# A two-layer decoder step on eight cores: the first layer by row tiles, its first tile's normalisations beneath the second tile's head pairs, and wider value products in the first attention

**Profile.** One profiled execution on the slowest core, in us unless ns is written; L12 is line 12 of the kernel. 1 busy time (PEld: TensorE's weight loads), 2 busy tenths in 40 slices (PEclk: granted clock), 3 DMA queues, 4 the chain that ended last, 5 costly groups with the idle time before them and its releaser, 6 DMA issues.

```text
span 175.5 us, 2420 instructions; the slowest of 8 cores (174.1 to 175.5 us)
## 1 busy us (share of the span) xinstructions
PE 164.9 (94%) x777; PEld 125.3 (71%) x777; DVE 122.7 (70%) x292; ACT 93.6 (53%) x260; POOL 80.7 (46%) x74
## 2 busy tenths in 40 slices
PE   6999989999999999999999999999999999999950
PEld 2375879989997734775788888888888888784410
DVE  4198977958741799786779996779496755206693
ACT  2028849738711673506527555564959678911411
POOL 6833991593794000570000558299998651600000
PEclk9998888888876888888888888888888888888875
DMA  5898999910077970000000000000000000000000
GB/s 125 223 229 190 274 331 296 315 40 0 0 118 165 210 225 3 0 0 0 2 0 0 4 0 0 0 4 4 0 0 0 0 0 0 4 0 0 0 2 30
DMA packets 9548, 12.26 MB, mean 70 GB/s; under 512 B 1048, under 2 KB 7872, under 8 KB 9280
## 3 DMA queue, kind: packets, MB, share of 16 engines
q1 hardware_dynamic: 9392, 11.98, 25.7%
q10 hardware_dynamic: 144, 0.13, 0.2%
HBM read 11.95 MB, written 0.16 MB: 69 GB/s over the span
## 4 chain that ended last, share of the span: by engine, by line
PE 76%; DVE 15%; DMA 3%; ACT 2%; issue 1%; SPq 1%; DVEq 0%
PE sc L360 29%; PE work L360 22%; PE ov L360 12%; PE tp L364 10%; DMA first<-in_w_qk 3%; PE tp L360 3%; DVE wide L1044 1%; DVE qk_rot L1034 1%; PE tp L529 1%; DVE stats L995 1%; DVE turn L1027 1%; DVE turn L1022 1%; SPq L317 1%; ACT wide L728 1%; DVE stats L1178 0%
## 5 line engine op out<-in xcount | busy, mean ns | idle before, releaser
L1610 POOL TENSOR_TENSOR drive<-drive,wide 128x512 f32<-128x512 f32 x8 | 10.2, 1273 | 34.6 <-DVE drive L1123 34.6
L856 ACT ACTIVATE probs<-sc,neg_max 128x256 f32<-128x256 f32 x32 | 14.9, 470 | 19.4 <-DVE neg_max L1394 19.4
L360 PE MATMUL sc<-second,first 128*128 128x256 f32 x64 | 21.9, 455 | 0.0
L360 PE MATMUL sc<-w_o,inner 128*128 128x256 f32 x64 | 19.4, 437 | 0.0
L1603 POOL TENSOR_TENSOR drive<-du,wide 128x1024 f32<-128x1024 f32 x8 | 18.8, 2358 | 0.5
L1394 DVE TENSOR_REDUCE neg_max<-sc 128x2 f32<-128x512 f32 x16 | 11.0, 685 | 10.1 <-PE sc L360 10.1
L360 PE MATMUL work<-x3T,w_q 128*128 128x256 f32 x64 | 18.0, 436 | 0.0
L360 PE MATMUL ov<-first,v 128*128 128x256 f32 x56 | 17.1, 436 | 0.0
L360 PEld LDWEIGHTS work<-x3T,w_q 128*128 128x128 f32 x64 | 14.2, 223 | 2.6
L360 PE MATMUL work<-zeros 128*128 128x512 bf16 x46 | 14.2, 469 | 1.7 <-DVE zeros L1411 1.7
L360 PEld LDWEIGHTS sc<-second,first 128*128 128x128 f32 x64 | 12.6, 222 | 4.5 <-issue 2.5
(11 more groups left out here) (260 smaller groups left out, 361.3 us busy)
## 6 DMA issues: line engine op xcount, KB each, us to landing
w_q<-in_w_q SPq DMA_DIRECT2D x1, 2048.0 KB, 13.4
w_o<-in_w_o SPq DMA_DIRECT2D x1, 2048.0 KB, 19.2
wide<-rows_scratch SPq DMA_DIRECT2D x4, 512.0 KB, 11.3
wide<-rows_scratch SPq DMA_DIRECT2D x4, 256.0 KB, 12.1
first<-in_w_qk SPq DMA_DIRECT2D x2, 256.0 KB, 4.4
w_f<-in_w_f SPq DMA_DIRECT2D x2, 256.0 KB, 7.0
w_k<-in_w_k SPq DMA_DIRECT2D x1, 512.0 KB, 10.3
w_v<-in_w_v SPq DMA_DIRECT2D x1, 512.0 KB, 13.1
```

Source lines behind the costliest of these rows:

```text
L360: return pe.matmul(out_, lhsT, rhs, start=first, stop=last)
L856: ins = nc.scalar.activation(probs1[:, h % 3, t, :], bk.ap[:, t * T:(t + 1) * T], ACT.Exp, bias=neg_max1[:, h, t:t + 1], accum_out=sums1[: ...
L1610: g.tensor_tensor(st, st, c_rep[:, k, :, :], ALU.mult).then_inc(pool_step, 1)
```

**Starting point.**

| | value |
|---|---|
| time, median of 3 | 177.31 us (177.18 to 177.58) |
| profiled execution | 177.35 us |
| span of its slowest core | 175.5 us |
| spans of the eight cores | 174.1 to 175.5 us |
| busy, share of the span | PE 94%, PEld 71%, DVE 70%, ACT 53%, POOL 46% |
| mean granted TensorE clock, by core | 0.813 to 0.822 |
| chain that ended last | PE 76%, DVE 15%, DMA 3%, ACT 2% |

**Computes.**

```python
x = _layernorm(x + L0_attn(x))          # 16 heads of 16, interleaved rope, causal softmax, output product
x = _layernorm(x + L0_xattn(x, ctx))    # q, k from ctx; softmax(q k^T) 256 x 256; x @ attention^T
x = _layernorm(x + L0_ffn(x))           # rows quantised to +-127 by row maximum, ternary weights, gamma, bias
x = _layernorm(x + L1_attn(x))          # 16 query heads of 128, 4 key heads, rope, window mask
x = _layernorm(x + L1_xattn(ctx, x))    # state-space scan over ctx, 16 states, gated by silu(x)
x = _layernorm(x + L1_ffn(x))           # products of values rounded to float8
```

**Modification.** The first attention works by row tiles. Its first tile is four units of four heads, its second tile eight units of two heads (pairs), each unit filling one 512-column bank; scores rotate through two banks and their maxima are one reduction a unit. The first half of x is loaded before the second, the rope, split and transposes of the first tile come first, and those of the second tile stand among the units. The first tile's chain of normalisations, up to its ternary product, is spread over the steps of the pairs; the second tile's follows the last pair. The transposed ternary weights share a bank with gamma and move beneath the pairs too; the softplus of the state-space part moves from the heads to behind them. Zeros stand at other places and in other counts, and a value product is seven heads wide (119 columns). Some buffers get places of their own where the new order needs it.

```diff
--- before.py
+++ after.py
@@ -48,17 +48,28 @@
-WARM = {"loads": 8, "rope": 7, "rows": 1, "quant": 15, "ffn": 15, "end": 15, "float8": 10}
-WIDE = 4
-QK_T = {0: (3, 4), 1: (5, 6), 2: (7,)}
-AT0 = {"energy": 1, "ctx_max": 2, "ctx_exp": 3, "silu": 4, "ctx_norm": 4, "ctx_T": 5, "weights": 6, "ssm_x": 8, "ssm_dt": 9,
-       "soft_in": 10, "soft_abs": 11, "softplus": 12, "float8": 7}
...
+WARM = {"loads": 8, "first": 3, "late": 2, "norm": 3, "rows": 2, "quant": 13, "ffn": 9, "end": 15, "float8": 10}
+WIDE = 7
+QUADS = H // 4
+UNITS0 = QUADS + PAIRS
+QK_STEP = {3: 0, 4: 1, 6: 2, 8: 3}
+STEPS0 = UNITS0 + 2
+AT0 = {"energy": 2, "ctx_max": 2, "ctx_exp": 3, "ctx_norm": 4, "scales": 3, "ctx_T": 5, "silu": 5, "weights": 6,
+       "norm": 5, "attn_T": 6, "attn_out": 7, "r1_T": 8, "ctx_out": 9, "quant": 10, "tern": 10, "ssm_x": 10, "xq_T": 12, "ssm_dt": 12, "ffn": 13}
+FLOAT8 = {4: 0, 5: 1, 6: 2, 7: 3, 8: 4, 9: 5, 12: 6}
...
+def unit(u):
+    return (0, range(4 * u, 4 * u + 4)) if u < QUADS else (1, range(2 * (u - QUADS), 2 * (u - QUADS) + 2))
@@ -250,36 +260,37 @@
-        sc = [bank("sc0", ["qk0"] + heads0[0] + ["attn_out", "ctx_out", "ffn"] + heads1[0]),
-              bank("sc1", ["qk1"] + heads0[1] + heads1[1] + ["end"]),
-              bank("sc2", ["ssm_in", "qkT2", "qkT5"] + heads0[2] + [("rstd", 2), "k23", ("wo", 0)])]
...
+        sc = [bank("sc0", ["qk0"] + units[0] + ["attn_out", "ctx_out", "ffn"] + heads1[0]),
+              bank("sc1", ["qk1"] + units[1] + heads1[1] + ["end"]),
+              bank("sc2", ["ssm_in"] + [f"qkT1_{j}" for j in range(QUADS)] + ["tern", ("rstd", 2), "k23", ("wo", 0)])]
...
+        row_bank = [ov, sc[0]]
+        rowT_bank = [work[0], tp[1]]
+        attn_bank = [(ov, "attn_0"), (work[1], "attn_1")]
@@ -318,9 +329,10 @@
-                load(f"qk_{k}", xT[:, k, :], dram["xT"][k * P:(k + 1) * P, :])
+                load(f"qk_{k}", xT[:, k, 0:P], dram["xT"][k * P:(k + 1) * P, 0:P])
                 load(f"qk_{k}", w_qk0[:, k, :], dram["w_qk0"][k * P:(k + 1) * P, :])
             load("early", early[:, :], dram["early"])
+            load("x_rest", xT[:, :, P:T], dram["xT"].rearrange("(k p) t -> p k t", p=P)[:, :, P:T])
@@ -430,71 +446,65 @@
+            def qk_transposes(t, j):
+                bk, job = qkT_bank[t][j], f"qkT{t}_{j}"
+                pe.wait_ge(split0, 2 * t + 2)
+                wait_free(bk, job)
                 blocks = [qk_split[:, t, c, 2 * p:2 * p + 2, :, :].rearrange("p h s d -> p (h s d)")
-                          for c in range(2) for t in range(TT)]
+                          for p in (2 * j, 2 * j + 1) for c in range(2)]
                 transposes(bk.ap, blocks, ident).then_inc(bk.full, 1)
...
+            def scores_a(u):
+                t, heads = unit(u)
+                bk, width = sc[u % 2], (t + 1) * P
+                j = heads[0] // 4
+                pe.wait_ge(qkT_bank[t][j].free, qkT_bank[t][j].after(f"qkT{t}_{j}"))
+                if u == 0:
                     pe.wait_ge(other_rows, 2)
-                if h == 0:
                     pe.wait_ge(s_const, 4)
-                wait_free(bk, f"head{h}")
-                for t in range(TT):
-                    dst = bk.ap[:, t * P:t * P + (t + 1) * P]
+                wait_free(bk, f"unit{u}")
+                for i, h in enumerate(heads):
+                    p, dst = h // 2, bk.ap[:, i * width:(i + 1) * width]
                     mm(dst, qT0[:, p, h % 2, t * P:(t + 1) * P], kT0[:, p, 0:t + 1, :], True, False)
                     ins = mm(dst[:, t * P:(t + 1) * P], ident_h[:, :], causal[:, :], False, True)
                 ins.then_inc(bk.full, 1)
...
+            def probs_T_a(u):
+                bk = tp[u % 2]
+                pe.wait_ge(sc[u % 2].free, sc[u % 2].after(f"unit{u}"))
+                wait_free(bk, f"unit{u}")
+                transposes(bk.ap, [probs0[:, u % 2, k * P:(k + 1) * P] for k in range(4)], ident).then_inc(bk.full, 1)
+            def values_a(u):
+                t, heads = unit(u)
+                pe.wait_ge(tp[u % 2].free, tp[u % 2].after(f"unit{u}"))
+                if u == 0:
                     pe.wait_ge(ov.free, ov.after("v"))
                     pe.wait_ge(v_ones, 1)
-                pt = probsT0[:, h % 3, :]
-                n = min(WIDE, H - h)
-                hs = slice(h * VH0, (h + n) * VH0)
-                def heads(t):
-                    return v0[:, t * H + h:t * H + h + n, :].rearrange("p n d -> p (n d)")
-                ins = mm(ov.ap[:, hs], pt[:, 0:P], heads(0), True, True)
-                if h == H - 1:
-                    ins.then_inc(ov.full, 1)
-                mm(work[1].ap[:, hs], pt[:, P:2 * P], heads(0), True, False)
-                ins = mm(work[1].ap[:, hs], pt[:, 2 * P:3 * P], heads(1), False, True)
-                if h == H - 1:
-                    ins.then_inc(work[1].full, 1)
+                bk = attn_bank[t][0]
+                for i, h in enumerate(heads):
+                    n = min(WIDE, H - h)
+                    for k in range(t + 1):
+                        at = (i * (t + 1) + k) * P
+                        ins = mm(bk.ap[:, h * VH0:(h + n) * VH0], probsT0[:, u % 2, at:at + P],
+                                 v0[:, k * H + h:k * H + h + n, :].rearrange("p n d -> p (n d)"), k == 0, k == t)
+                if heads[-1] == H - 1:
+                    ins.then_inc(bk.full, 1)
@@ -502,39 +512,57 @@
+            def rows_add(t, from_T, job, lhsT, rhs, alone=True):
+                bk = row_bank[t]
+                pe.wait_ge(rowT_bank[t].free, rowT_bank[t].after(from_T))
+                if alone:
...
+                for k in range(KD):
+                    ins = mm(bk.ap[:, 0:D], lhsT[:, k, t * P:(t + 1) * P], rhs[:, k, :], alone and k == 0, k == KD - 1)
+                ins.then_inc(bk.full, 1)
@@ -611,53 +639,70 @@
                 project_qk0(t)
             pe.wait_ge(s_w["v"], 16)
             rows_out(ov, xT, w_v0).then_inc(ov.full, 1)
+            pe.wait_ge(s_w["early"], 16)
+            for j in range(2):
+                qk_transposes(0, j)
             ctx_qk()
-            ssm_in()
-            pe.wait_ge(s_w["early"], 16)
-            keep_warm("rope")
-            pe.wait_ge(split0, 2 * TT)
-            for p in range(3):
-                qk_transposes(p)
-            for s in range(H + LAG_V):
-                if s < H:
+            for s in range(STEPS0):
+                if s < UNITS0:
                     scores_a(s)
-                for p in QK_T.get(s, ()):
-                    qk_transposes(p)
-                if 0 <= s - LAG_T < H:
-                    probs_T_a(s - LAG_T)
-                if 0 <= s - LAG_V < H:
-                    values_a(s - LAG_V)
+                if s == 0:
+                    for j in range(2, QUADS):
+                        qk_transposes(0, j)
+                    ssm_in()
+                if s in QK_STEP:
+                    qk_transposes(1, QK_STEP[s])
+                if s == AT0["ctx_out"]:
+                    rows_add(0, "r1_T", "ctx_out", r1T, xattnT)
+                if s == AT0["ffn"]:
+                    ffn_a(0)
+                if s == UNITS0 + 1:
+                    keep_warm("late", sc[1])
+                if 0 <= s - 2:
+                    values_a(s - 2)
+                if 1 <= s <= 2:
+                    keep_warm("first")
+                if s == UNITS0:
+                    keep_warm("late", sc[1])
+                if s == AT0["r1_T"]:
+                    r1_rows_T(0)
+                if 0 <= s - 1 < UNITS0:
+                    probs_T_a(s - 1)
                 if s == AT0["energy"]:
                     energy()
+                if s == AT0["ctx_T"]:
+                    ctx_T()
+                if s == AT0["attn_T"]:
+                    rows_first(0)
+                    attn_rows_T(0)
+                if s == AT0["attn_out"]:
+                    attn_out_a(0)
+                if s == AT0["tern"]:
+                    tern_rows()
                 if s == AT0["ssm_x"]:
                     ssm_x()
-                if s == AT0["ctx_T"]:
-                    ctx_T()
+                if s == AT0["xq_T"]:
+                    xq_rows_T(0)
                 if s == AT0["ssm_dt"]:
                     ssm_dt()
-            pe.wait_ge(s_w["x_in"], 16)
-            pe.wait_ge(s_w["o0"], 16)
-            rows_first("attn_out", x_in)
-            chain_T("attn_T", attn0, attn0_ready)
-            rows_add("attn_T", attn0T, w_o0)
-            chain_T("r1_T", r1, None, between="rows")
-            for bk in row_bank:
-                wait_free(bk, "ctx_out")
-            rows_add("r1_T", r1T, xattnT, alone=True)
-            tern_T()
-            gamma_rows()
-            keep_warm("quant")
-            chain_T("xq_T", xq0, xq0_ready)
-            pe.wait_ge(tp[1].free, tp[1].after("tern_T"))
-            for bk in row_bank:
-                wait_free(bk, "ffn")
-            rows_add("xq_T", xq0T, w_ternT, alone=True)
-            keep_warm("ffn")
```

(189 more changed lines are left out.)

392 lines of the change are left out of this document (181 added, 211 removed).

**Forecast.** The prediction took TensorE's serial queue to bound the stretch up to layer 1's keys. Gains of 5 us at most, against 0.8 us of zeros and about 3 us of new waits, gave -1.1 us: 176.2 us, range 173.2 to 179.0.

**After the run.** Run time went up by 4.8%.

| | before | after |
|---|---|---|
| time, median | 177.35 us (177.18 to 177.68, 10 executions) | 185.99 us (185.72 to 188.87, 9 executions) |
| ratio, 95% interval | | 1.0485 [1.0467, 1.0503] |
| profiled execution | 177.35 us | 185.74 us |
| spans of the cores | 174.1 to 175.5 us | 174.6 to 183.9 us |
| first transposes of q, k to the end of the last value products | 35.8 us | 45.4 us |

The first transposes start 2.8 us sooner (12.7 to 13.0 us on most cores, before 15.3 to 15.8). The first attention then takes 9.6 us more, the chain behind it 1.2 us more: -2.8 + 9.6 + 1.2 = +8.0 us at the start of layer 1, and 8.6 us at the end. The stretches are those of six of the eight cores, to 0.1 us; after the change the attention takes 46.4 us on the two others, and the chain behind it 18.6 and 19.1 us on two.

The account below looks back on a forecast made before the run.

Parts of the forecast that it names:

- TensorE bounds it, so what moves under the pairs costs its time: Up to layer 1's keys: TensorE's serial queue, busy 26.00 us from 25 to 51 us, pays for work moved under pairs.
- About 3 us of new waits, from two banks, first drains and VectorE: First attention: two score banks instead of three, first drains and VectorE, already busy 19.03 of 26 us, cost about 3 us.
- Gains of 5 us at most, and -1.1 us in sum: Whole kernel: gains at most 5 us, against 0.8 us of zeros and about 3 us of new waits, make -1.1 us.
- the step from 38 to 41 zeros: Between rope and last transposes: 38 products of zeros become 41, at 3.94 us for 15, costing 0.8 us.
- The wider value products are free: Attention loop: value products growing from 68 to 119 columns cost nothing, pace 0.54 us for four records.
- Transposes 2.5 us sooner: Start of first attention: first transposes, at 15.72 us behind both ropes, can start about 2.5 us sooner by tile.
- Zeros cost 0.8 us more: Between rope and last transposes: three more products of zeros, 41 instead of 38, cost 0.8 us.
- The clock of 0.66 in the tail, worth 1.3 us: From 51 to 58 us: granted clock 0.66 against 0.81 around it, a possible gain of 1.3 us.
- Paired operations halve, some 2 us, and nine zeros for fifteen give 1.6 us: Closing chain: six or seven two-tile operations halve, some 2 us; nine zeros instead of 15 before last transposes, 1.6 us.
- a fall of 3.6: Tail behind the attention: gains of some 2 us from halved paired operations and 1.6 us from fewer zeros.
- The way to a longer time: maxima and the last root held by other work, 179 us: VectorE's waits for tile 0's chain hold maxima, decays hold the last root: two or three us more; slower had 0.38.

**Why the change made the kernel slower.**

**The main cause.** The first attention grew by 9.6 us, from 35.8 to 45.4 us, which is more than the whole loss of 8.6 us (it starts 2.8 us sooner). Before, it was bound by TensorE alone: TensorE held 32.55 of 35.8 us in the chain of waits, its chain ran from head to head with nothing of another engine between (from 25 us on), and it stood idle for 0.95 us. After, units fill a whole bank, two banks rotate, and the units' maxima, exponentials and drains stand between transposes and value products: TensorE holds 22.73 of 45.4 us in the chain, ScalarE 11.03 and VectorE 10.32, and TensorE is idle for 6.4 us. The two others grew by 18.4 us, TensorE's part shrank by 9.8 (its clock was 1.00 instead of 0.81, and it works beneath the others' waits), issue adds 0.8: 9.4 of the 9.6 us. With the first tile's chain moved out of the units altogether, the attention still took 42.45 us and TensorE still stood for 6.2 us. With other work moved behind VectorE's next maxima it took 43.4 us. So most of the growth, 6.7 us, stays whatever is done with the first tile's chain; up to 1.7 of it are zeros, and some is other work that now stands among the units. How it splits among two banks, larger units, row tiles and the order of the drains wasn't tried. The trace points at the last: of TensorE's 6.4 us, 4.8 are waits for ScalarE's drains of transposes that TensorE had finished. In ScalarE's queue a drain stands behind the next unit's exponentials, which waited up to 3.9 us for their maxima; in the kernel before the drains stood ahead of them. A kernel with the drain put first would tell.

**TensorE bounds it, so what moves under the pairs costs its time.** Half right. The first tile's chain beneath the units did cost TensorE's time: without it the attention was 2.9 us shorter, 2.7 of them busy time of TensorE. But TensorE no longer bounded the whole: it had been busy for 26.00 of 26.00 us, and after the change it stood for 4.3 of 27.00 us in the units. A busy row tells what bounds the old order; the new order has to be walked through engine by engine. Nor did the sum have a term for the moved work.

**About 3 us of new waits, from two banks, first drains and VectorE.** This is the term that failed. It was too small, and its place was right only in part: TensorE's idle time in the attention grew by 5.5 us and its busy time by 4.1, 9.6 us together, where 3 us of waits and 0.8 of zeros were counted. ScalarE and VectorE together grew by 18.4 us in the chain, and TensorE made up only 9.8 us of it. One round trip without any of the first tile's work (drain 0.69, maxima 0.61, exponentials 0.84, drain 0.50 us, and 0.60 for a step of the float8 weights in VectorE's queue) is 3.2 us of other engines, and with 1.6 us of TensorE it takes 4.92 us, in which TensorE had work for 4.04. The same kinds of operation stand in the trace of the kernel before, in other sizes, so such a round could have been estimated there. That the two banks as such held anything is not shown.

**Gains of 5 us at most, and -1.1 us in sum.** The gains named add up to more, 2.5 + 0.3 + 1.3 + 2 + 1.6 = 7.7 us, and nothing says why only 5 count; with 5 the sum is -1.2. The six zeros fewer ahead of the last transposes were also counted twice, since they are already in the step from 38 to 41 zeros.

**The wider value products are free.** Right: in the changed kernel, at one clock, eight records of 119 columns took 1.05 to 1.15 us, eight of 68 and 51 columns 1.09 us.

**Transposes 2.5 us sooner.** Right: 2.8 us.

**Zeros cost 0.8 us more.** Small, as counted, but measured only in another way: with the ten zeros among the units left out the stretch fell by 1.7 us where the clock held, and by nothing where it fell.

**The clock of 0.66 in the tail, worth 1.3 us.** This was true of two of eight cores only; on the six others, the way from the last value products to the xq transposes was 1.05 us shorter already. The change then made a lower one, on every core: behind the 4.4 us for which TensorE waits ahead of the xq transposes the granted clock is 0.50 (the level of 1.2 GHz), from about 73 to 79 us on five cores and to about 76 us on three.

**Paired operations halve, some 2 us, and nine zeros for fifteen give 1.6 us.** Both missed. The scaling took 1.35 us for one tile where two had taken 0.73, since the softplus of GpSimd, moved from the heads to behind them, now runs beside VectorE's chain. With its two-input operations given one input, the way from norm to xq transposes fell from 12.73 to 10.40 us. Nine zeros took 4.05 us at 0.50, fifteen had taken 3.94. What TensorE did for the first tile had stood, before, in the waits of VectorE's chain, which zeros filled, so by the chain of waits moving it out freed nothing there; no run tried this alone. The tail grew by 1.2 us on six cores, and by 0.15 on the two slowest of before, where a fall of 3.6 was counted on.

**The way to a longer time: maxima and the last root held by other work, 179 us.** The first half is right in kind: ScalarE waited up to 3.9 us for a maximum, and with VectorE's other work behind the next maxima the attention fell by 2.0 us. But what stood ahead of the maxima in the longest hold was the cross attention's normalisation (1.75 us) and work on the float8 weights, not the first tile's chain. The decays (exponentials of the state-space scan on ScalarE) held nothing in the changed kernel: the xq transposes to the rstd rows took 4.95 to 5.75 us (before 6.04), and 4.8 to 5.75 with the decays put behind the root. They held the root only once GpSimd's operations were changed (6.56 us, and 4.99 with the decays behind), and putting them behind it moved the wait to the first scores of layer 1 (8.1 us behind the rstd rows instead of 5.7 to 6.1). The range ended at 179.0 us, 7 below the time, because no rival had a different bound for the whole attention.

The Trainium skill, in GPSIMD Engine Reference, § 8 Key points, says that GpSimd shares its SBUF interfaces with VectorE and contends with VectorE instructions in a 2-port mode or with two SBUF inputs. The trace agrees for the two-input operation (0.16 became 1.15 us). A scaling of two values per partition, with one input, was held as well (0.16 became 1.12 us); whether it ran in such a mode the trace does not show. What the run with the changed operations shows is that it mattered whether GpSimd's own operation had two inputs: beside its one-input ones the same three took 0.49, 0.17 and 0.41 us.

**What to carry to other kernels.**

Before work is regrouped into larger units with fewer buffers, write down one round trip of a unit through all engines, with durations from the profile, and compare it with the work the first engine has in that time; here a round of 4.92 us held 3.2 us of other engines and only 4.04 us of TensorE's work, and a stage that had been bound by TensorE alone came to wait for others as well. Look in each queue at what stands ahead of the operation that the next engine waits for: a drain behind exponentials behind a maximum carried a hold on VectorE through to TensorE. An operation that moves off the critical stage goes somewhere: look at which engine shares its new place (GpSimd's two-input operations beside small operations of VectorE cost 2.3 us against one-input ones), and move work only out of stretches where its engine is what ends the wait. A tail that waits on VectorE gains nothing from less TensorE work in it.

**What the runs showed of the hardware.**

- The granted clock before was 0.81 from 14 us on, with TensorE busy for 34.84 of 35.79 us in the attention; after, 1.00 for the first 72 us on most cores (busy for 38.94 of 45.38 us), then 0.50 behind 4.4 us of idle, then 0.81 in layer 1. Dense work alone doesn't settle it: on another chip the same kernel before had a mean of 0.97 to 0.99, and cores 0 and 1 of the kernel after were granted 1.00 in layer 1, where they took 92.3 us and the others about 99 (spans of 174.6 us on core 0 and 183.9 on core 4, mean clocks of 0.973 and 0.870).
- The Trainium skill, in TensorE: Matmul & The Clock Gate, Part 1 (The HAM clock gate), tells of a limiter at 13/16 of the clock once three cores of a die run dense matmuls. The level agrees (0.81). Its reach does not: the page has the whole die go to that level, while from 84 to 100 us cores 0 and 1 stand at 1.00 beside cores 2 and 3 of their die at 0.81.
- Chips differ: the kernel before took 177.35, 165.72 and 172.24 us on three of them, while two stretches of the changed kernel, run at a granted clock near 1.00 on both (45.4 and 12.73 us), were the same on the first and the third.
- One GpSimd operation of 1.26 us with two inputs held a 128x1 operation of VectorE for 1.15 us; beside ones of about 1.5 us with one input VectorE's small operations were held for 0.33 us at most (0.49 instead of 0.16 us), and most not at all.
